# Score banks for the queries, split plain values, reordered narrow projections, butterflies inside the pair loop, and a running sum in halves

## What was changed

- Wide heads: the next pair's queries are computed at tiles 6 and 7 instead of 3 and 8, into the second bank of a score buffer, which the short tiles that follow don't use, instead of a slot of the transposed probabilities.
- Plain attention: values and probabilities are kept in two parts, and the value product is three fp32r passes in place of one f32 product.
- Narrow projections: another order. For each tile the value product comes first, then queries and keys (now two PSUM banks), then the input transposes of the next tile (now one bank), then the turn of the tile before. The first product waits for the memsets.
- Narrow pairs: the weights of the feed-forward load early, and twelve butterfly steps of 1,024 columns run on GpSimd inside pairs 1 to 6, before the Hadamard product instead of after it.
- Narrow output: two buffers each, all reciprocals at once, no butterflies.
- Feed-forward: the first one also loads and splits the weights of the running sum.
- Gated running sum: two halves of 512 tokens, inputs of the second between the products of the first; the second half's scan starts at zero and adds the last column of the first.

The core of the diff (semaphore declarations and most removed lines, which stand in the kernel above, are left out):

```diff
-    QUERIES_AT = (3, 8)
+    QUERIES_AT = (6, 7)
+    FREE_BANK = 1
...
+                    pe.wait_ge(query_read, 2 * n + lt.QUERIES_AT.index(i - 6) + 1)
                 rows = slice(q * P, (q + 1) * P)
...
-                        queries(n + 1, half, lt.slot(s, lt.query_job[half]))
+                        pe.wait_ge(exp_done, NTL * n + i + 1)
+                        queries(n + 1, half, ps_s[:, half, lt.FREE_BANK, :], query_done)
...
                 if t + 2 < NT:
                     ln.vector_scale(v, t + 2)
+                if t >= 1:
+                    values_low(t - 1)
+            values_low(NT - 1)
...
-                    pe.wait_ge(pt_by_vector, t + 1)
+                    pe.wait_ge(pt_lo, 2 * t + 2)
                     if least >= 2:
...
                     for k in range(NT):
-                        mm = pe.matmul(ps_y[:, 0:D], pt[:, k, :], vo[:, k, :], start=(k == 0), stop=(k == NT - 1))
+                        mm = split3(pe, ps_y[:, 0:D], (pt_h[:, k, :], pt_l[:, k, :]), (vo_h[:, k, :], vo_l[:, k, :]),
+                                    k == 0, k == NT - 1)
                     mm.then_inc(y_done, 1)
             staged(2, pe, step)
...
-                                   ACT.Copy).then_inc(pt_by_scalar, 1)
+                    for n in range(2):
+                        act.activation(pt_h[:, 4 * n:4 * n + 4, :], ps_t[:, n, :].rearrange("p (k c) -> p k c", c=P),
+                                       ACT.Copy).then_inc(pt_hi, 1)
                 if one:
                     act.wait_ge(max_done, i + 1)
...
                 if two:
                     t = i - 1
-                    v.wait_ge(p_t_done, t + 1)
-                    if least >= 2:
-                        v.wait_ge(y_done, t)
-                    v.tensor_copy(pt[:, 4:8, :], ps_t[:, 1, :].rearrange("p (k c) -> p k c", c=P))\
-                        .then_inc(pt_by_vector, 1)
+                    for n in range(2):
+                        v.wait_ge(pt_hi, 2 * t + n + 1)
+                        v.tensor_tensor(pt_l[:, 4 * n:4 * n + 4, :], ps_t[:, n, :].rearrange("p (k c) -> p k c", c=P),
+                                        pt_h[:, 4 * n:4 * n + 4, :].bitcast(F32), ALU.subtract).then_inc(pt_lo, 1)
                 if one:
                     v.wait_ge(scores_done, i + 1)
...
+            def rows(t):
+                if t >= 1:
+                    pe.wait_ge(xt_lo, t)
+                ln.tensor_transpose(pe, ps_x, t)
+            def project(t):
+                pe.wait_ge(xt_hi, t + 1)
+                pe.wait_ge(xt_lo, t + 1)
+                if t >= 2:
+                    pe.wait_ge(st_lo, 2 * t - 2)
+                if t >= 1:
+                    pe.wait_ge(v_lo, t)
+                for out, cols, sem in ((ps_v[:, 0:D], slice(2 * D, 3 * D), v_done), (ps_qk[:, t % 2], slice(0, 2 * D), qk_done)):
+                    for c in range(KD):
+                        cs = slice(c * P, (c + 1) * P)
+                        mm = split3(pe, out, (xt_h[:, t % 2, cs], xt_l[:, t % 2, cs]), (w_h[:, c, cols], w_l[:, c, cols]),
+                                    c == 0, c == KD - 1)
+                    mm.then_inc(sem, 1)
+            def turn(t):
+                pe.wait_ge(st_lo, 2 * t + 2)
+                if t >= 1:
+                    pe.wait_ge(by_scalar, 2 * t)
+                    pe.wait_ge(by_vector, 2 * t)
+                for c in range(2 * NP):
+                    mm = pe.transpose(ps_t[:, c // 4, (c % 4) * P:(c % 4 + 1) * P], st_flat[:, c * P:(c + 1) * P],
+                                      g.ident[:])
+                mm.then_inc(st_t_done, 1)
+            rows(0)
+            pe.wait_ge(w_lo, 2)
+            pe.wait_ge(filled, 8)
+            for t in range(NT):
+                project(t)
+                if t + 1 < NT:
+                    rows(t + 1)
+                if t >= 1:
+                    turn(t - 1)
+            turn(NT - 1)
...
+                act.activation(g.vx[:, :, t, :, 0:HD], values, ACT.Copy).then_inc(v_hi, 1)
+                act.wait_ge(qk_done, t + 1)
+                if t >= 1:
+                    act.wait_ge(st_t_done, t)
+                for a in range(2):
+                    act.activation(HIGH[a], twice[t % 2][a], ACT.Copy).then_inc(st_hi, 1)
...
+                if t + 1 < NT:
+                    rows(t + 1)
+                if t >= 1:
+                    keep(t - 1)
+            keep(NT - 1)
...
+            def rows(t):
+                v.wait_ge(xt_hi, t + 1)
+                if t >= 2:
+                    v.wait_ge(qk_done, t - 1)
+                v.tensor_tensor(xt_l[:, t % 2], ps_x[:, 0:KD * P], xt_h[:, t % 2].bitcast(F32),
+                                ALU.subtract).then_inc(xt_lo, 1)
+            def keep(t):
+                v.wait_ge(st_t_done, t + 1)
+                for n in range(2, 4):
+                    v.tensor_copy(g.qk[:, 4 * n - NP:4 * n + 4 - NP, t * P:(t + 1) * P],
+                                  ps_t[:, n, :].rearrange("p (k c) -> p k c", c=P)).then_inc(by_vector, 1)
+            ln.vector_scale(v, 0)
+            ln.vector_last(v)
+            ln.vector_scale(v, 1)
+            rows(0)
+            for n, (cols, scale) in enumerate(parts):
+                v.wait_ge(w_hi, n + 1)
+                v.scalar_tensor_tensor(w_l[:, :, cols], w[:, :, cols], scale, w_h[:, :, cols].bitcast(F32),
+                                       ALU.mult, ALU.subtract).then_inc(w_lo, 1)
+            for t in range(NT):
+                v.wait_ge(v_hi, t + 1)
+                v.tensor_tensor(g.vx[:, :, t, :, 2 * HD:3 * HD], values, g.vx[:, :, t, :, 0:HD].bitcast(F32),
+                                ALU.subtract).then_inc(v_lo, 1)
+                if t >= 1:
+                    keep(t - 1)
+                v.wait_ge(st_hi, 2 * t + 2)
+                for a in range(2):
+                    v.tensor_tensor(LOW[a], qk[:, t % 2, a], ONE_HIGH[a].bitcast(F32), ALU.subtract).then_inc(st_lo, 1)
+                if t + 1 < NT:
+                    rows(t + 1)
+                if t + 2 < NT:
+                    ln.vector_scale(v, t + 2)
+            keep(NT - 1)
...
+                    sp.dma_start(g.fly[0], dram["w2f"]).then_inc(w2_loaded, 16)
             sp.wait_ge(slot_loaded[0], LOAD * (NP // 2 - 1))
             sp.wait_ge(slot_loaded[1], LOAD * (NP // 2))
-            sp.dma_start(g.w2f_raw, dram["w2f"]).then_inc(g.ffn_loaded, 16)
             sp.dma_start(g.w13_raw, dram["w13"]).then_inc(g.ffn_loaded, 16)
...
         @block.tensor
...
+            def butterfly(i):
+                stage, half, minus = i // 4, i // 2 % 2, i % 2
+                src = g.fly[stage % 2].rearrange("p (a two j) d -> p a two j d", two=2, j=1 << stage)
+                dst = g.fly[1 - stage % 2].rearrange("p (a two j) d -> p a two j d", two=2, j=1 << stage)
+                if stage < 2:
+                    of = (slice(2 * half, 2 * half + 2), slice(None)) if stage == 0 else (slice(half, half + 1), slice(None))
+                else:
+                    of = (slice(None), slice(2 * half, 2 * half + 2))
+                side = lambda x, k: x[:, of[0], k, of[1], :]
+                if i == 0:
+                    pool.wait_ge(w2_loaded, 16)
+                if stage:
+                    pool.wait_ge(fly_done, 4 * stage)
+                pool.tensor_tensor(side(dst, minus), side(src, 0), side(src, 1),
+                                   ALU.subtract if minus else ALU.add).then_inc(fly_done, 1)
...
+                    if t in nj.FLY_AT and 1 <= n <= NP - 2:
+                        butterfly(2 * (n - 1) + nj.FLY_AT.index(t))
...
+            for n in range(NP):
+                pair(n, n % 2, n == 0, n == NP - 1)
...
+            def turn(t):
+                pe.wait_ge(on_done, t + 1)
+                if t >= 2:
+                    pe.wait_ge(ot_copied, t - 1)
+                for c in range(KD):
+                    mm = pe.transpose(ps_t[:, t % 2, c * P:(c + 1) * P], on[:, t % 2, c * P:(c + 1) * P], g.ident[:])
+                mm.then_inc(on_t_done, 1)
+            def project(t):
+                pe.wait_ge(ot_copied, t + 1)
+                if t >= 2:
+                    pe.wait_ge(y_added, t - 1)
+                for c in range(KD):
+                    mm = pe.matmul(ps_y[:, t % 2, 0:D], ot[:, t % 2, c, :], w[:, c, :], start=(c == 0), stop=(c == KD - 1))
+                mm.then_inc(y_done, 1)
+            pe.wait_ge(g.ffn_loaded, 32)
...
+                    mm = pe.matmul(ps_f[:, j, :], g.had[:], g.fly[1][:, j, :], start=True, stop=True)
...
+            turn(0)
...
+                act.activation(g.w2f[:, k:k + 2, :], ps_f[:, k:k + 2, :], ACT.Copy, scale=FF ** -0.5).then_inc(had_kept, 1)
+            act.wait_ge(g.ffn_loaded, 32)
+            for t in range(NT):
+                act.wait_ge(on_t_done, t + 1)
+                if t >= 2:
+                    act.wait_ge(y_done, t - 1)
```

(226 more changed lines are left out.)

376 lines of the change are left out of this document (85 added, 291 removed).

## The computation

```
x += latent_attention(ln(x))     # 16 heads, 192 wide queries/keys, causal softmax
x += experts(ln(x))              # top 2 of 8, plus a shared one
x += plain_attention(ln(x))      # one head, width 256, no mask
x += experts(ln(x))
x += narrow_attention(ln(x))     # 16 heads of width 16, causal
x += ffn(ln(x))                  # silu(x W1') * (x W3'), Walsh-Hadamard transform over 1024, W2'
x += gated_cumsum(ln(x))
x += ffn(ln(x))

def gated_cumsum(x):
    t = depthwise_conv3(x) + conv_b
    u, v = x @ Wu.T + bu, x @ Wv.T + bv
    gates = sigmoid(relu(x @ Wg1.T + bg1) @ Wg2.T + bg2)
    return t + (cumsum(u * gates, axis=1) * (v * gates)) @ Wu
```

## Where the time went without the edit

| what | before |
|---|---|
| median of 3 runs | 1374.59 us (1372.07 to 1375.68) |
| the profiled execution | 1373.26 us, span 1371.5 us |
| TensorE busy, its weight loads | 1202.6 us (88%), 984.5 us (72%) |
| VectorE, ScalarE, GpSimd busy | 793.7, 697.6, 351.0 us |
| mean granted TensorE clock | 0.947 of full |

### Profiler output for the unedited kernel

The page is one execution under the profiler, slowest core; times in us unless marked ns, Lnnn a source line. Parts: engine busy times, 40 slices in busy tenths (PEclk is TensorE's granted clock), DMA queues, the critical chain, the costliest instruction groups (busy, mean ns, idle before and its releaser), DMA issues. The chain is left out here.

```text
span 1371.5 us, 22302 instructions
## 1 busy us (share of the span) xinstructions
PE 1202.6 (88%) x7068; PEld 984.5 (72%) x7068; DVE 793.7 (58%) x1864; ACT 697.6 (51%) x1504; POOL 351.0 (26%) x347
## 2 busy tenths in 40 slices
PE   5977888888888889998999998789999986987798
PEld 3535676667667779997879998657777754874587
DVE  3745776577667556564335665568777736335421
ACT  3535666566667525553225554448888853222122
POOL 2641321232020040000000002016566555341033
PEclk9988999999999999999999999979999986996799
DMA  4200000000000320000000000000100300010000
GB/s 149 71 19 4 19 19 5 16 19 15 6 16 17 99 91 1 0 0 1 1 1 23 0 0 3 1 16 16 32 17 16 108 9 0 1 28 0 0 1 31
DMA packets 13100, 29.92 MB, mean 22 GB/s; under 512 B 2480, under 2 KB 8096, under 8 KB 12384
## 3 DMA queue, kind: packets, MB, share of 16 engines
q1 hardware_dynamic: 11792, 27.96, 6.6%
q10 hardware_dynamic: 1232, 0.98, 0.3%
HBM read 23.36 MB, written 1.11 MB: 18 GB/s over the span
## 5 line engine op out<-in xcount | busy, mean ns | idle before, releaser
L905 DVE TENSOR_REDUCE a_negmax<-a_ps_s 128x1 f32<-128x128 f32 (+7 forms) x128 | 96.1, 751 | 85.8 <-PE a_ps_s L758 84.2
L849 ACT ACTIVATE a_pt_h<-a_ps_t 128x512 fp32r<-128x512 f32 (+1 forms) x192 | 87.4, 487 | 84.2 <-PE a_ps_t L767 84.0
L767 PE MATMUL a_ps_t<-g_ident,g_space 128*128 128x128 f32 x576 | 88.7, 280 | 42.1 <-DVE a_q_l L938 23.7
L930 DVE TENSOR_TENSOR a_pt_l<-a_ps_t,a_pt_h 128x512 fp32r<-128x512 f32 (+1 forms) x192 | 101.1, 551 | 25.9 <-ACT a_pt_h L849 22.5
L2094 POOL TENSOR_TENSOR f_w2f_l<-g_space,f_w_l 128x512 fp32r<-128x512 f32 x72 | 91.8, 1286 | 76.9 <-ACT g_space L1989 76.4
L1982 ACT ACTIVATE f_w_l<-c_ps_t 128x512 fp32r<-128x512 f32 x144 | 86.2, 598 | 39.7 <-PE c_ps_t L1914 33.0
L837 ACT ACTIVATE g_space<-a_ps_s,a_negmax 128x128 f32<-128x128 f32 (+7 forms) x128 | 95.0, 742 | 21.2 <-DVE a_negmax L905 19.4
L66 PE MATMUL m_ps_b<-m_w_h,m_xt_h 128*128 128x352 f32 (+1 forms) x288 | 99.6, 346 | 2.0 <-DVE m_xt_l L1268 2.0
L767 PEld LDWEIGHTS a_ps_t<-g_ident,g_space 128*128 128x128 f32 x576 | 63.1, 143 | 47.8 <-DVE a_q_l L938 22.5
L67 PE MATMUL m_ps_b<-m_w_l,m_xt_h 128*128 128x352 f32 (+1 forms) x288 | 94.8, 329 | 0.0
L68 PE MATMUL m_ps_b<-m_w_h,m_xt_l 128*128 128x352 f32 (+1 forms) x288 | 94.6, 329 | 0.0
(11 more groups left out here) (368 smaller groups left out, 3522.5 us busy)
## 6 DMA issues: line engine op xcount, KB each, us to landing
a_wh<-wh SPq DMA_DIRECT2D x8, 576.0 KB, 3.6
g_space<-a_rows SPq DMA_DIRECT2D x16, 256.0 KB, 3.8
f_w_h<-c_qq SPq DMA_DIRECT2D x14, 256.0 KB, 3.7
g_space<-w SPq DMA_DIRECT2D x8, 397.0 KB, 5.5
c_qq<-w SPq DMA_DIRECT2D x1, 2048.0 KB, 9.5
mr_w_raw<-w SPq DMA_DIRECT2D x1, 1536.0 KB, 9.2
g_X<-x SPq DMA_DIRECT2D x1, 1024.0 KB, 5.5
g_space<-wb SPq DMA_DIRECT2D x1, 1024.0 KB, 4.6
```

Source lines behind the costliest of these rows:

```text
L767: mm = pe.transpose(ps_t[:, lt.slot(s, job), (k - k0) * P:(k - k0 + 1) * P], p[:, i % lt.SLOTS_P, k * P:(k + 1) * P], g.ident[:])
L849: act.activation(pt_h[:, lt.row(u) + k0:lt.row(u) + k1, i % 2 * P:(i % 2 + 1) * P], ps_t[:, lt.slot(s, job), 0:(k1 - k0) * P].rearrange("p ...
L905: v.tensor_reduce(negmax[:, i % lt.SLOTS_P:i % lt.SLOTS_P + 1], ps_s[:, i % 2].rearrange("p a c -> p (a c)")[:, 0:(q + 1) * P], AX, ALU.ma ...
L930: v.tensor_tensor(pt_l[at], ps_t[:, lt.slot(s, job), 0:(k1 - k0) * P].rearrange("p (k c) -> p k c", c=P), pt_h[at].bitcast(F32), ALU.subtr ...
```

## Timing with the edit

Run time went down by 2.9%.

The changed kernel takes 1336.21 us (median of 4 runs, 1325.59 to 1339.08) against 1375.13 us (4 runs, 1372.07 to 1381.16) for the kernel before: a ratio of 0.9706, 95% interval 0.9667 to 0.9745, or 39 us less. The forecast was 1342 us, in a range of 1320 to 1361.

What follows compares the result with a forecast made beforehand. TensorE was taken to bound nearly the whole span, idling in four places where the change acts. Terms -18 - 5 + 13 + 3 - 9 - 16 = -32 us gave 1342 us, 8 in 10 between 1320 and 1361.

Steps and rivals of the forecast that it cites:

- The wide heads, forecast -18: Wide latent heads: queries through free score banks remove TensorE's 23.7 us wait before transposes for VectorE, about -18 us.
- a row of 23.7 us: Wide heads: TensorE's profiled wait for VectorE to empty the query slots, some 1.7 us at each of 14 halves.
- The narrow projections, forecast +13: Narrow projections: the new order makes a tile longer and starts later, behind the memsets, +13 us.
- a ring: Narrow projections: a tile's copies wait for the previous turn, now behind the projection; the next input's low part follows the copies.
- forecast: 7.5 and 6: Narrow projections: time per tile, about 7.5 us in the new order and about 6 us in the old.
- The butterflies inside the narrow pairs, forecast +3: Narrow pairs: twelve butterflies of 2.53 us go between GpSimd's jobs and a little leaks, +3 us.
- Plain attention, forecast -5: Plain attention: three split value passes a little cheaper than 29.0 us as f32, second copy hidden behind scores, -5 us.
- The narrow output (forecast -9): Narrow output: without butterflies beside it and with two buffers, about 31 us instead of 40, -9 us.
- the running sum (-16): Gated running sum: weights split earlier, halves overlapping, scans and products no longer serial at its end, -16 us.
- The other side, 1404 us: Strongest slower case: projections at 1.2 GHz (+34 us) and all butterfly time showing (+27 more), about 1404 us.
- the 34 us of this path: Narrow projections in the slower case: TensorE idles so much it runs at 1.2 GHz, about 4 us a tile, +34.

## Afterwards

### Why the prediction was nearly right, and where its terms were not

**The total.** 1342 us were forecast and 1336 measured, with the reason in the right place: waits of TensorE that the change takes away. But the sum is nearer than its terms. The two traces lie 48 us apart and the medians 39, since the profiled execution of the changed kernel is the fastest of its four, 11 us under their median. The six other traces, of the old or the new code of a stage, show where that lies. The narrow output took 44.6 to 47.5 us in four traces with the old code, and 36.6, 41.8, 41.8 and 45.3 us in four with the new: 5 us less on average and not 9. The running sum took 64.8 to 68.8 us against 53.5 to 54.6: 12 us less and not 14. With these two means the stages add up to about -42, near the medians' 39. The wide heads gave 19 us more than forecast, all other stages together 9 less than forecast, so errors on both sides cancelled in part: that is luck.

**The wide heads, forecast -18, are the main cause.** The kernel before with this part of the change alone took 1338.65 us against 1373.58: 35 of the 39 us. What happened is seen in one wait of the kernel before, in its timeline (start, duration, operation, wait and who ended it):

```profile
257.81 0.33 PE L767 MATMUL a_ps_t<-g_ident,g_space 128*128 128x128 f32 x1 [2.29 <-DVE a_q_l L938]
```

The queries of the next pair borrowed a slot of the transposed probabilities, so the next transpose had to wait until VectorE had split them. VectorE is not the limit of the stage (250 us busy of 381), but it works in its own order: here a row maximum of 1.09 us stood ahead of the two operations that split the queries (1.51 us).

```profile
255.12 1.09 DVE L905 TENSOR_REDUCE a_negmax<-a_ps_s 128x1 f32<-128x896 f32 x1 [1.76 <-PE a_ps_s L758]
256.24 1.51 DVE L938 SCALAR_TENSOR_TENSOR a_q_l<-a_ps_t,g_kvw_s,a_q_h 64x512 fp32r<-64x512 f32 x2
```

In a bank that nobody else wants at that moment, the transposes need not wait for this. One pair before and one after; columns are window, length, busy PE, weight loads, VectorE, ScalarE, GpSimd, granted clock, DMA share, GB/s.

```profile
230.32:276.53 46.21, 39.72 (x249) 31.64 (x250) 30.87 (x54) 29.06 (x68) 10.60 (x14) 0.96 0.05 15
```

```profile
205.50:245.48 39.98, 37.21 (x251) 30.19 (x251) 30.65 (x54) 28.85 (x70) 10.62 (x14) 1.00 0.06 17
```

A pair is 6.2 us shorter: 3.7 of them idle time, 2.5 busy. Against a pair before in which the clock had not fallen (44.98 us, TensorE busy for 38.13) it is 5.0 us shorter, 4.1 idle and 0.9 busy. VectorE, ScalarE and GpSimd do the same work in both, within 0.3 us.

What was wrong is the size of this term: "about -18" discounted a row of 23.7 us, as if part of the wait would turn up elsewhere. It was worth more than the row. Over the stage TensorE idled 28 us less: the 23.7, and 4.6 behind the low parts of the probabilities. And it was 9.2 us less busy with the same products. Part of that is the clock: before, it was at half for 10 us of this stage, in three stretches, which makes 5 us at most; in the changed kernel it never was once the pairs ran. With useless products in the wait it stayed at full rate, a pair took 44.7 to 45.1 us instead of 45.0 (where it had not fallen before) or 46.4 (where it had), and the kernel gained 7 us. The rest was not isolated; it would fit that the last product before each wait is counted to its end, where otherwise the next one overlaps it, but that is not shown.

Was it the new place in the tile order or the new bank? With the place alone and the old slots the kernel took 1364.9 us, 9 less. 13.8 us of the wait stayed, and the 4.6 behind the low parts were gone already. The bank gives the rest, some 26 of 35. Up to 14 us of these 26 are the clock (an estimate from its mean over the executions: 0.938 with the place alone, 0.948 with the bank too).

**The idea that such a wait costs about twice its length, through the clock,** was too large for the kernel before. The granted clock did fall to half (1.2 GHz) behind the wait. Timeline of the kernel before, passes of the first score product after it, all of 512 columns; the first two start 0.23 us apart, the next ones 0.43:

```profile
259.26 0.44 PE L67 MATMUL a_ps_s<-h_kt_l,a_q_h 128*128 128x512 f32 x1
259.49 0.63 PE L68 MATMUL a_ps_s<-h_kt_h,a_q_l 128*128 128x512 f32 x1
259.92 0.63 PE L66 MATMUL a_ps_s<-h_kt_h,a_q_h 128*128 128x512 f32 x1
```

It stayed there from 259.5 to 262.9 us, but fell in three of the seven pairs only. The Trainium skill, TensorE: Matmul & The Clock Gate, section "Part 1: The HAM clock gate", says that the clock has these two levels and follows how busy TensorE has been; the trace agrees (mean clock 0.96 in the pair of before shown above, 1.00 in that of the changed kernel). Kept busy, though, the kernel gained only 7 us, where taking the wait away gained 35. With the place alone it came nearer: there each of seven pairs had one wait of 1.97 us, and the clock fell at every one.

**The narrow projections, forecast +13, cost 14.3 us between the traces and 20 by time** (1315.89 us with the old order put back). The reading was right: a ring. Timeline of the changed kernel, one tile of it (a turn is 16 transposes; the first line shows the last seven of one):

```profile
837.83 0.93 PE L1711 MATMUL c_ps_t<-g_ident,f_w2f_l 128*128 128x128 f32 x7
...
838.86 1.09 ACT L1752 ACTIVATE f_w2f_l<-c_ps_qk 128x512 fp32r<-128x512 f32 x2 [3.03 <-PE c_ps_t L1711]
...
839.83 0.39 ACT L1736 ACTIVATE f_w_l<-c_ps_x 128x256 fp32r<-128x256 f32 x1
...
841.18 0.36 PE L66 MATMUL c_ps_v<-f_w_l 128*128 128x256 f32 x1 [2.42 <-ACT f_w_l L1736]
...
843.57 1.91 PE L1711 MATMUL c_ps_t<-g_ident,f_w2f_l 128*128 128x128 f32 x16
...
845.58 1.09 ACT L1752 ACTIVATE f_w2f_l<-c_ps_qk 128x512 fp32r<-128x512 f32 x2 [3.03 <-PE c_ps_t L1711]
```

ScalarE's copies wait 3.03 us for the turn of the tile before; the input of the next tile stands behind the copies; TensorE waits 2.42 us for that input, and the next turn stands behind the projection. A tile takes 6.72 us where the old order took 5.32 (forecast: 7.5 and 6). Of the 14.3 us, 6.2 are the later start: the first product comes 8.6 us behind the stage's mark instead of 2.4, after a wait of 8.9 us for GpSimd's memsets. Between the products of the first tile and those of the last lie 5.4 us more, seven differences of 1.4 less some 4 us that the old order loses at its first two tiles, and the end costs 2.7. Both tiles were forecast too long, their difference nearly right. Cutting the ring in one place did little: the turn ahead of the projection brought 6.52 us a tile, and only with ScalarE's copies out of the turn's banks moved too did it come to 6.03.

**The butterflies inside the narrow pairs, forecast +3, cost nothing:** 198.4 us and 198.5. The size was wrong as well: they were priced at 2.53 us from a row of 1,024 columns, but they take 512 columns, not the 1,024 of the change's list. Timeline of the changed kernel:

```profile
923.03 1.28 POOL L2133 TENSOR_TENSOR g_space<-g_space 128x512 f32<-128x512 f32 x1
```

Twelve of these are 15 us of GpSimd in a stage of 210 where it had been busy for 122.

**Plain attention, forecast -5, gave 1.6 between the traces.** The loop did what was forecast: the values of a tile take 3.0 us in three split passes instead of 3.6, and the tiles follow each other at 8.13 us instead of 8.77, 3.8 us over six of them and 0.6 at the last. The forecast left out the ends. The first block, which now splits the values, is 0.7 us longer, and the last tile's split costs 0.6. The first score products took 1.6 us more, for they ran at half clock (granted clock 0.51 from 611.1 to 614.5 us). All four traces with the new code have this fall, and one of the four with the old; what brings it was not tried.

**The narrow output (forecast -9) and the running sum (-16)** read -8.9 and -14.2 in the two traces, but -5 and -12 over all traces, so that the hit of the first is luck of the clock: 0.87 in the changed kernel's own trace, 0.71 in another of the same code. Neither was put back on its own. Together with plain attention and the butterflies they have a check: the changed kernel with the old projections took 57.7 us less than the kernel before, the wide heads alone 34.9. That leaves 23 us for these four (26 by the ratios, give or take 12), where the means of the traces give 19.

**The other side, 1404 us,** needed the projection ring at 1.2 GHz. The clock in that stage was 0.90, as before (0.91): waits of about 2.5 us a tile did not bring it down there. With the turn moved ahead of the projection it did fall in the loop, once, and that tile took 8.04 us instead of 6.52. So there is such a mechanism, but it struck one tile, where the 34 us of this path needed it in all of them.

### What to carry to other kernels

- A product whose result takes a slot of someone else's ring of buffers makes that ring wait for its reader. Look for a bank that lies idle at some moment of the loop, and place the product at that moment. Price the wait at its full row or a little more where TensorE bounds the stage, not at a discount.
- Before moving one engine's operations, write the ring out as a chain over all engines, in each one's program order. Moving one link shortens it only up to the next engine's order.
- Where a change holds several parts, put each large one back by itself: here the kernel without the new order of the projections is the fastest, 1315.89 us.

### What was not expected of the hardware

- The same code runs at visibly different clocks from one execution to the next. The narrow output's Hadamard products in the trace of the changed kernel, and in that of the changed kernel with the old projections (timelines):

```profile
1092.97 5.10 PE L2199 MATMUL c_ps_f<-g_space,c_had 128*128 128x256 f32 x16 [0.66 <-PEq L1819]
```

```profile
1080.22 6.74 PE L2187 MATMUL c_ps_f<-g_space,c_had 128*128 128x256 f32 x16 [0.66 <-PEq L1807]
```

  Over the stage the clock was 0.87 in one and 0.71 in the other, and the stage 5 us longer. Executions of the changed kernel lay 14 us apart, 1%, so a smaller difference between two kernels can't be read from one trace each.

- VectorE's operations with both inputs in SBUF slow down beside GpSimd's. The split of the output's weights, groups of the kernel before, where butterflies ran beside it, and of the changed kernel, where GpSimd was idle:

```profile
L2188 DVE TENSOR_TENSOR f_w_l<-c_qq,f_w_h (+1 forms) x8 | 10.3, 1285 | 0.5 <-ACT f_w_h L2171 0.5
```

```profile
L2233 DVE TENSOR_TENSOR f_w_l<-c_qq,f_w_h 128x512 fp32r<-128x512 f32 x8 | 5.5, 684 | 0.0
```

  Four of the eight took 1.2 to 2.8 us before, the other four 0.7. The longest (timeline of the kernel before):

```profile
1139.75 2.83 DVE L2188 TENSOR_TENSOR f_w_l<-c_qq,f_w_h  x1
```

  It began 0.26 us behind the start of a butterfly that ran from 1139.49 to 1142.02 us, and ended 0.56 us behind its end. The Trainium skill, SBUF — State Buffer, section "SBUF: two separate sides", says that such an operation and a GpSimd operation that reads SBUF share a port pair as an exclusive lock, and that the loser blocks wholly. The rows agree: 684 ns on average with GpSimd idle, 1,285 beside the butterflies, and the longest waited out nearly the whole of one.
